# Storing a transposed chunk whole from two 1 MB buffers, and folding through one buffer, in a two-layer dense-adjacency graph kernel

## The edit

A transposed chunk goes to one of two buffers of 1 MB. Its two halves are still copied separately, but there is one store of 8 KB per partition after the second, and the first half's copy waits until the store before last has landed. Of the two fold buffers one is left, so a fold waits for the row sum of the chunk before it, no longer for that of the chunk before that. Loads of `at_scratch` wait for one store in place of two.

```diff
-    ATS = 3
+    ATS = 2
...
-        a_t = [sb(f"a_t{s}", [P, 2, IB], f32) for s in range(ATS)]
-        fold = [sb(f"fold{s}", [P, TI, IB // 2], f32) for s in range(2)]
+        a_t = [sb(f"a_t{s}", [P, TI, IB], f32) for s in range(ATS)]
+        fold = sb("fold", [P, TI, IB // 2], f32)
...
-                    for h in range(2):
-                        n = st_no[b, c, h]
-                        sp.wait_ge(at_out[n % ATS], 16 * (n // ATS + 1))
+                    n = st_no[b, c, 0] // 2
+                    sp.wait_ge(at_out[n % ATS], 16 * (n // ATS + 1))
...
             def fold_rows(k):
                 pool.wait_ge(a_in[slot_of[k]], 16 * slot_no[k])
-                wait(pool, rs_done, k - 1)
-                nc.gpsimd.tensor_tensor(fold[k % 2][:, :, :], a_nat[slot_of[k]][:, :, 0:IB // 2],
+                wait(pool, rs_done, k)
+                nc.gpsimd.tensor_tensor(fold[:, :, :], a_nat[slot_of[k]][:, :, 0:IB // 2],
                                         a_nat[slot_of[k]][:, :, IB // 2:IB], ALU.add).then_inc(folded, 1)
...
             def evac_at(g):
                 n = sts[g]
                 act.wait_ge(tr_done, trs[g] + 1)
-                wait(act, at_out[n % ATS], 16 * (n // ATS))
-                nc.scalar.activation(a_t[n % ATS][:, :, :], t_ps[trs[g] % 2][:, :, :], ACT.Copy).then_inc(at_done, 1)
+                k = g // 2
+                if g % 2 == 0:
+                    wait(act, at_out[k % ATS], 16 * (k // ATS))
+                nc.scalar.activation(a_t[k % ATS][:, 2 * (g % 2):2 * (g % 2) + 2, :], t_ps[trs[g] % 2][:, :, :],
+                                     ACT.Copy).then_inc(at_done, 1)
 
             def save_at(g):
-                _, b, c = chunks[g // 2]
-                n = sts[g]
-                act.wait_ge(at_done, n + 1)
-                act.dma_start(at_dram[b * NB + c][:, 2 * (g % 2):2 * (g % 2) + 2, :],
-                              a_t[n % ATS][:, :, :]).then_inc(at_out[n % ATS], 16)
+                k = g // 2
+                _, b, c = chunks[k]
+                if g % 2 == 1:
+                    act.wait_ge(at_done, sts[g] + 1)
+                    act.dma_start(at_dram[b * NB + c], a_t[k % ATS][:, :, :]).then_inc(at_out[k % ATS], 16)
...
-                act.wait_ge(at_out[s], 16 * ((sts[G0] - s + ATS - 1) // ATS))
+                act.wait_ge(at_out[s], 16 * (NB * NB // ATS))
...
-                nc.vector.tensor_reduce(rparts[b % 2][:, :, c:c + 1], fold[k % 2][:, :, :], AX.X, ALU.add).then_inc(rs_done, 1)
+                nc.vector.tensor_reduce(rparts[b % 2][:, :, c:c + 1], fold[:, :, :], AX.X, ALU.add).then_inc(rs_done, 1)
```

## What the kernel has to compute

```python
# x: (8192, 128) f32, adj: (8192, 8192) f32
def layer0(t, x, A, alpha, W, b):
    A1 = alpha * A with (1 - alpha) added on the diagonal
    x = (1 / A1.sum(axis=1))[:, None] * A1 @ x      # 0 where the sum is 0
    return relu(x @ W.T + b)

def layer1(x, A, W1, b1, W2, b2, sigma, k):         # sigma 1, k 4
    z = leaky_relu(_lap_mul(A, x) @ W1 + b1, 0.1)   # d * (A @ (d * x)), d = rowsum(A) ** -0.5
    S = exp(-sqrt(pairwise squared distances of z) / 2), the 4 nearest of each row kept
    return _lap_mul(S + A, x) @ W2 + b2

x = layernorm(x + layer0(...)); x = layernorm(x + layer1(...))
```

## The kernel as it stood

| profiled execution before | |
|---|---|
| own time | 3894.02 us |
| span | 3892.2 us |
| granted TensorE clock, mean | 0.992 |
| PE / DVE / ACT / POOL busy | 94% / 77% / 67% / 49% |
| DMA, mean | 270 GB/s |
| stores of `a_t` to `at_scratch` | 512, of 512.0 KB |
| loads of `in_adj_dram` | 256, of 1024.0 KB |
| fold, GpSimd, one | 2410 ns |
| copy into `a_t`, ScalarE, one | 1028 ns |

### Its profile

One profiled execution on the slowest core, in us unless ns is written; L12 is line 12 of the kernel. 1 busy time (PEld: TensorE's weight loads), 2 busy tenths in 40 slices (PEclk: granted clock), 3 DMA queues, 4 the chain that ended last, 5 costly groups with the idle time before them and its releaser, 6 DMA issues.

```text
span 3892.2 us, 49951 instructions
## 1 busy us (share of the span) xinstructions
PE 3662.7 (94%) x18242; PEld 2986.6 (77%) x18242; DVE 2979.6 (77%) x2412; ACT 2606.4 (67%) x3022; POOL 1917.5 (49%) x1407
## 2 busy tenths in 40 slices
PE   6889999999999999999998999999999999788887
PEld 5777778888888888877776788888888888566666
DVE  5777777666666555688886988888888888677877
ACT  6766666666656555576775688888888777554544
POOL 3444444444333333200001367777778777588774
PEclk9999999999999999999999999999999999999999
DMA  9999999999999999998992144444445444689997
GB/s 333 385 364 371 360 366 370 356 351 345 334 324 324 314 307 294 305 339 325 337 346 106 59 156 156 156 156 158 154 166 187 162 148 148 211 317 318 326 320 246
DMA packets 360707, 1050.60 MB, mean 270 GB/s; under 512 B 29232, under 2 KB 82928, under 8 KB 310288
## 3 DMA queue, kind: packets, MB, share of 16 engines
q1 hardware_dynamic: 278544, 762.15, 58.4%
q10 hardware_dynamic: 73728, 268.47, 17.4%
q0 software_dynamic: 8192, 16.79, 1.3%
HBM read 741.28 MB, written 306.02 MB: 269 GB/s over the span
## 4 chain that ended last, share of the span: by engine, by line
PE 67%; DMA 13%; DVE 9%; ACT 4%; issue 3%; POOL 2%; SPq 1%; POOLq 0%; ACTq 0%; DVEq 0%
PE acc L1058 9%; PE acc L1060 9%; PE t_ps L1044 9%; PE acc L1059 9%; DMA a_nat<-at_scratch 6%; PE t_ps L1160 6%; PE t_ps L1162 5%; PE t_ps L1161 5%; DVE a_lo L803 4%; PE t_ps L1169 4%; DMA a_nat<-in_adj_dram 3%; ACT a_hi L610 3%; DMA at_scratch<-a_t 3%; PE x_ps L1068 3%; PE x_ps L1066 3%
## 5 line engine op out<-in xcount | busy, mean ns | idle before, releaser
L610 ACT ACTIVATE a_hi<-a_nat 128x1024 fp32r<-128x1024 f32 x784 | 822.5, 1058 | 440.2 <-PE acc L1060 235.4
L469 POOL TENSOR_TENSOR fold<-a_nat 128x1024 f32<-128x1024 f32 x256 | 617.0, 2410 | 969.5 <-DVE rparts L809 948.0
L803 DVE TENSOR_TENSOR a_lo<-t_ps,a_hi 128x1024 fp32r<-128x1024 f32 x512 | 624.7, 1222 | 539.3 <-ACT a_hi L610 538.7
L616 ACT ACTIVATE a_t<-t_ps 128x1024 f32<-128x1024 f32 x512 | 526.1, 1028 | 572.6 <-PE t_ps L1044 407.2
L1058 PE MATMUL acc<-a_hi,v_hi 128*128 128x512 f32 x2016 | 858.3, 426 | 54.2 <-DVE a_lo L803 47.3
L1060 PE MATMUL acc<-a_lo,v_hi 128*128 128x512 f32 x2016 | 795.2, 394 | 0.0
L1059 PE MATMUL acc<-a_hi,v_lo 128*128 128x512 f32 x2016 | 791.3, 393 | 0.0
L531 POOL TENSOR_TENSOR a_lo<-a_nat,a_hi 128x1024 fp32r<-128x1024 f32 x270 | 649.7, 2407 | 272.8 <-ACT a_hi L610 270.6
L803 DVE TENSOR_TENSOR a_lo<-a_nat,a_hi 128x1024 fp32r<-128x1024 f32 x514 | 623.0, 1221 | 176.7 <-ACT a_hi L610 170.1
L997 DVE MAX8 rparts<-sc 128x8 f32<-128x8192 f32 x64 | 556.4, 8693 | 160.8 <-ACT sc L735 160.8
L735 ACT ACTIVATE sc<-t_ps 128x1024 f32<-128x1024 f32 x512 | 524.0, 1025 | 204.1 <-PE t_ps L1169 143.2
(11 more groups left out here) (111 smaller groups left out, 4460.7 us busy)
## 6 DMA issues: line engine op xcount, KB each, us to landing
a_nat<-at_scratch SPq DMA_DIRECT2D x392, 1024.0 KB, 5.1
a_nat<-in_adj_dram SPq DMA_DIRECT2D x256, 1024.0 KB, 9.8
at_scratch<-a_t ACTq DMA_DIRECT2D x512, 512.0 KB, 6.9
u_scratch<-u_sb SPq DMA_DIRECT2D x95, 256.0 KB, 2.0
y<-u_scratch SPq DMA_DIRECT2D x64, 256.0 KB, 2.7
term<-in_x_dram SPq DMA_DIRECT2D x16, 256.0 KB, 11.4
x_scratch<-y SPq DMA_DIRECT2D x16, 256.0 KB, 10.1
term<-x_scratch SPq DMA_DIRECT2D x64, 64.0 KB, 1.8
```

The lines of the kernel that those rows point to most:

```text
L469: nc.gpsimd.tensor_tensor(fold[k % 2][:, :, :], a_nat[slot_of[k]][:, :, 0:IB // 2], a_nat[slot_of[k]][:, :, IB // 2:IB], ALU.add).then_inc ...
L610: nc.scalar.activation(a_hi[split_of[g]][:, :, :], src, ACT.Copy).then_inc(hi_done, 1)
L803: nc.vector.tensor_tensor(a_lo[split_of[g]][:, :, :], src, a_hi[split_of[g]][:, :, :], ALU.subtract).then_inc(lo_done, 1)
```

## On the chip

Change in run time: +5.1%.

The changed kernel takes 4097.85 us (median; 4093.14 to 4105.52), the kernel before 3896.86 us beside it: a ratio of 1.0507, 95% interval 1.0486 to 1.0528. It is 201 us slower, outside the forecast range of 3890 to 4010 us. The profiled execution has a span of 4103.7 us against 3892.2.

A forecast was written before the change was run, and what follows sets the result against it. The prediction took pass 0 as bound by transfers early and TensorE later. About 105 early chunks at 0.4 us each add 42 us, later ones nearly nothing, to 3895 us: 3940 us, 80% range 3890 to 4010.

The forecast's parts named there:

- the load would start 6.7 us later: Pass 0: with one fold buffer a chunk's fold ends at about 510.1, so its slot's next load starts 6.7 us later.
- 8.5 us for a load from issue to landing: Pass 0 load queue: with less in flight, a load lands in about 8.5 us, against 10.3 us measured before.
- The prediction's own sum: Early pass 0, one slot: 6.7 + 1.2 + 8.5 = 16.4 us over 2.5 periods, given as 6.3 to 6.6 us per chunk.
- 0.4 us, the low end: Pass 0, first 600 us: the time added per chunk, from 5.9 us to the low end of 6.3 to 6.6 us.
- the loss, 42 us: Pass 0, first 600 us: about 105 chunks at 0.4 us each add 42 us; later chunks add nearly nothing.
- The later room of 9 us for a load: Later pass 0, chunks of 6.6 us, TensorE never resting: a load has 9 us to land, so nearly nothing is added.
- room of 7.8 us for a 1 MB store to land: Pass 0 stores: a buffer is wanted again after 8.8 us less 1.0 us of copy, leaving 7.8 us for 1 MB.

## Looking back

### Why the prediction was wrong: the mechanism was right, the round was sized too short, and it was thought to matter only early

**The main cause.** With one fold buffer, a chunk's fold waits for the row sum of the chunk before it, which VectorE runs only after it has split both transposed halves of the fold's own chunk. Its input slot, free at the last transpose before the change, is then held until the fold's end, and its next load starts that much later. One fold buffer alone, with the old stores, took 4111.27 us, 1.0516 times the time before; the whole change has 1.0507. With one buffer kept and VectorE's row sum moved a chunk earlier, the time came back to 3932.94 us (1.0069). Moved by half a chunk, it followed: 3966.17 us with the row sum half a chunk earlier and 4224.98 us with it half a chunk later, around 4083.24 us with neither (all three with GpSimd's `rstd` a chunk earlier).

**Right: the slot is loaded later, and slower is the result.** The prediction read from the timeline that the load would start 6.7 us later, 6.9 us after the slot's last transpose, and said slower with a chance of 0.70. After the change the load starts 6.98 us after it in the median, which is one chain: ScalarE's two copies, VectorE's low part and row sum, the fold. In the trace of the changed kernel, the transposes that start at 499.53 us show it; the next load of their slot is issued at 507.54:

```profile
499.53 1.03 PE L1046 MATMUL t_ps<-consts,a_nat 128*128 128x128 f32 x8
...
500.60 1.03 ACT L617 ACTIVATE a_t<-t_ps 128x1024 f32<-128x1024 f32 x1 [0.30 <-PE t_ps L1046]
...
501.53 1.02 ACT L609 ACTIVATE a_hi<-t_ps 128x1024 fp32r<-128x1024 f32 x1
...
502.58 1.23 DVE L805 TENSOR_TENSOR a_lo<-t_ps,a_hi 128x1024 fp32r<-128x1024 f32 x1 [0.77 <-ACT a_hi L609]
...
503.72 1.21 DVE L811 TENSOR_REDUCE rparts<-fold 128x4 f32<-128x1024 f32 x1
...
505.08 2.38 POOL L468 TENSOR_TENSOR fold<-a_nat 128x1024 f32<-128x1024 f32 x1 [3.50 <-DVE rparts L811]
```

In the mean of the loads from 200 to 600 us, a slot's next load was issued 1.6 us after its last transpose before the change and 7.3 us after it now, 5.7 us later: the slot from which the 6.7 was read had been loaded anew after only 0.2 us. Later in that trace, a row sum at 1200.48 us releases the fold at 1201.84, whose end releases the load at 1204.30, and TensorE waits for its data until 1214.05. TensorE's waits for such loads went from 52.6 to 193.1 us.

**Right: queues shorten and landings with them.** Predicted were 8.5 us for a load from issue to landing, measured 8.2 (before 10.3), at a DMA share from 200 to 400 us of 0.87 in place of 1.02.

**Wrong: the size per chunk.** The prediction's own sum, 16.4 us over 2.5 chunk periods, gives 6.6 us per chunk, 0.7 us more than the 5.9 before. It widened that to 6.3 to 6.6 without a reason and counted 0.4 us, the low end. Measured were 57 chunks in 400 us, 7.0 us each, 1.1 us more. The step that failed in the sum is that it let TensorE transpose a chunk at the moment its load lands, and put nothing for the time that landed data still wait. Three slots in turn make a round of three periods: 17.6 us before, 21.1 after. The sum amounts to a round of 19.7 us at its 6.6 us per chunk: 8.5 for the landing, nothing from there to the first transpose, 4.5 for both transposes and the half period between them (3.3 us), 6.7 for the held slot. The changed kernel's trace has 8.2, about 1.5, 4.1 and 7.3 us (means from 200 to 600 us, the landing a median). Landed data that wait are thus the largest part that is missing, about 1.5 us per round or 0.5 us per chunk, and the longer hold adds 0.6 us per round; the landing and the transposes take 0.7 us back.

What makes TensorE late for landed data was not tested by a run of its own. One part can be VectorE's new wait for `rstd`, a small operation of the layer norm that GpSimd runs behind a late fold, 58.3 us in sum; with `rstd` computed a chunk earlier the time fell by 15 us by the medians and by 28 us by the ratios. Another can be TensorE after a wait: the eight transposes at 510.50 us, after 4.03 us of waiting, took 1.97 us where others took 1.03:

```profile
501.78 1.03 PE L1046 MATMUL t_ps<-consts,a_nat 128*128 128x128 f32 x8
...
510.50 1.97 PE L1046 MATMUL t_ps<-consts,a_nat 128*128 128x128 f32 x8 [4.03 <-DMA a_nat<-in_adj_dram]
```

The granted clock from 510 to 513 us is 0.50, the lower of its two levels (1.2 GHz for 2.4), and the mean granted clock from 200 to 400 us fell from 0.99 to 0.92. TensorE's busy time rose by 80.8 us over the span (3662.7 to 3743.5) for the same instructions, which is an estimate of the most that the clock can have cost; no run here kept the clock up with the fold late, so its share stays open. It is not needed for every part of the loss: from 1200 to 1400 us the clock was 1.00, and TensorE was still busy only 188.81 us of 200 instead of 199.65.

**Wrong: the scope.** The prediction put the loss, 42 us, into the first 600 us, which it took for some 105 chunks (by the trace it is about 99), and nearly nothing behind them. By chunk 96 the loss was already 118 us, and another 101 us came after it. The later room of 9 us for a load was rounded up: 2.5 periods of 6.6 us less 1.2 and 6.7 leave 8.6 us, beside a load taken at 8.5. Between 1000 and 1400 us a round took 19.9 us before and 21.1 after. Of the 21.1, the median landing takes 8.4 us, both transposes 4.4 and the held slot 7.1, which alone make 19.9: the room was used up without any wait of landed data, and over pass 0 landings run from 5.2 to 10.7 us around the median. In that stretch TensorE waited for loads 18 times, for 23.3 us. So the round of the slots still held the pace where TensorE had been busy nearly all the time, and a chunk took about 7.0 us up to chunk 192, where before it took 6.2 to 6.8 from chunk 128 to chunk 224.

**The store: put at nothing, and a small cost.** The prediction saw room of 7.8 us for a 1 MB store to land, where 512 KB took 7.0, and put no separate time to it. With the store changed alone and folds in two buffers, the kernel took 3938.72 us, 1.008 times the time before (1.0056 to 1.0104). ScalarE's copies waited 263.1 us for stores instead of 164.3, with a median landing of 8.7 us from 200 to 600 us, more than the room of 7.8. With the late fold on top this cost disappears (72.3 us of such waits), since the loads hold everything back: the two effects don't add. The larger packets brought little. From 200 to 600 us the store queue moved 70.78 MB in 44.6% of the 16 DMA engines' time before, and 66.98 MB in 40.1% with the store changed alone: 24.8 and 26.1 GB/s per engine (megabytes by share times 6400 us), 5% more. With the fold late it is 24.0 GB/s with the old stores and 25.3 with the new, again some 5% more. First the queue before, then with the store changed alone:

```profile
q10 hardware_dynamic: 19445, 70.78, 44.6%
```

```profile
q10 hardware_dynamic: 9185, 66.98, 40.1%
```

The Trainium skill, page "Perfetto Trace Analysis", section "DMA Optimizations", says that batching transfers from 2 KB to 4 or 8 KB can improve throughput dramatically. For the step from 4 to 8 KB per partition in this kernel the traces show these 5%; a step from 2 KB is in no run here.

### What to carry to other kernels

A buffer that looks private to two side engines (here fold and row sum) can hold the input slots: before cutting it, list what frees a slot, and add up one slot's whole round, load included, against the number of slots times the period. If memory forces the smaller buffer, move its consumer earlier in its engine's program: here one fold buffer with an earlier row sum cost no more than two (3932.94 and 3938.72 us). And when side work is delayed, look for small operations that stand behind it in the same program, as `rstd` did behind the fold.

### What the runs showed of the hardware

Doubling the bytes per partition of a store, from 4 to 8 KB, raised the rate per DMA engine from 24.8 to 26.1 GB/s only, with the stores and their buffers alone changed.

The landing of a load gave part of a delay back. Between 200 and 600 us a 1 MB load landed in 10.3 us before, at a DMA share of about 1.0; in 8.2 us in the changed kernel, at 0.87 and 0.92; and in 6.4 us with the row sum half a chunk later, at 0.82 and 0.88. Beside the same kernel without that last move, where a load landed in 8.0 us, the later row sum added 3.5 us to the rest of a round in that stretch, but cost only 0.46 us per chunk over pass 0 (last folds at 1947.2 and 1828.8 us), where 1.0 us had been expected.

TensorE's eight transposes took 1.97 us at a granted clock of 0.50, after 4.03 us of waiting, and 1.03 us at 1.00.
